# A causal mask added by TensorE matmuls instead of selected by GpSimd, with re-ordered transfers, in a ViT layer kernel

### Which function is being tuned?

```python
h = einsum('bnf,fh->bnh', patches(x, 16), tok_W)              # 196 tokens of 768 -> 256
z = layernorm(h)
q, k, v = low-rank projections of z, 16 heads of 16; 8 of the 16 entries of q and k are rotated (RoPE)
scores = einsum('bhqd,bhkd->bhqk', q, k) / sqrt(16)
scores = where(causal, scores, -inf); att = softmax(scores)
h = h + einsum('bhqk,bhkd->bhqd', att, v).reshape(b, t, 256) @ Wc
z = layernorm(h)
h = h + gelu(z @ bw1.T + b1) @ bw2.T + b2                     # bw = mean(|w|) * sign(w)
```

### Which lines change?

After the change a matmul of the identity with a bf16 matrix `later_bf` (0 on and below the diagonal of allowed pairs, -1e30 elsewhere) writes the mask into PSUM ahead of the scores, which are then accumulated on it; the exponentials of the masked entries are zero, and GpSimd's selects and their semaphore are gone. `weigh` waits for the exponentials themselves. Beside it:

- q's 12 transfers into its stack are issued as soon as q's parts are there, ahead of k's; ScalarE writes the unrotated half of the first bf16 part straight from PSUM, and VectorE only the rotated half.
- The copies `h_new` to `h_next` to `h_now` on ScalarE give way to a store to DRAM and a load from it.
- ScalarE normalises the tokens of the first layernorm, from a scale and a shift, instead of VectorE.
- The load of the next x is issued behind those of the softmax shares and the maxima instead of ahead of them.
- VectorE divides by the softmax sums (`divide`) ahead of `finish`, and the last part of k and some of the statistics are spread over the pass.

```diff
 def scores_t(c, i):
+    bank = far_banks[unit % 3][:, 0:2 * T]
+    pe.matmul(bank.rearrange("k (h q) -> k h q", h=2)[:, :, 0:P], w["ident_bf"][:, :],
+              w["later_bf"][:, :].unsqueeze(1).to_broadcast([P, 2, P]), start=True, stop=False, skip_group_check=True)
     for j in range(2):
-        mm = pe.matmul(far_banks[unit % 3][:, j * T:(j + 1) * T], k_stack[:, h, at:at + P], q_stack[:, h, at:at + T],
-                       start=True, stop=True)
+        mm = pe.matmul(bank[:, j * T:(j + 1) * T], k_stack[:, h, at:at + P], q_stack[:, h, at:at + T],
+                       start=False, stop=(j == 1), skip_group_check=True)
 def scores_t_near(c, i, front):
+    pe.matmul(near[0:keys, 0:4 * keys].rearrange("k (h q) -> k h q", h=4), w["ident_bf"][0:keys, 0:keys],
+              w["later_bf"][0:keys, 0:keys].unsqueeze(1).to_broadcast([keys, 4, keys]), start=True, stop=False, skip_group_check=True)
...
 def weigh(c, i, front):
-    pe.wait_ge(masked_done.sem, masked_done.count(c, 2 * i + 2))
+    pe.wait_ge(exp_far.sem, exp_far.count(c, 2 * i + 2))
+    pe.wait_ge(exp_near.sem, exp_near.count(c, i + 1))
...
 # SyncE, body
-    if prefetch:
-        load_x(c + 3, c + 2)
     if ffn:
         spread_shares(c - 1)
     if attend:
         load_guard(c)
+    if prefetch:
+        load_x(c + 3, c + 2)
+    if ffn:
+        load_h(c - 1)
+    if front:
+        store_h(c + 1)
     if late:
         store(c - 2)
 # SyncE, load_stack
-    for i, made in enumerate((part0_done, part1_done, part2_done)):
-        value = known(sp, made.all(n))
+    for side, stack in ((0, q_stack), (1, k_stack)):
+        for i, made in enumerate((part0_done, part1_done, part2_done)):
+            value = known(sp, made.count(n, side + 1))
...
 # ScalarE
+    if m % 2 == 0:
+        act.copy(part[0][:, m, :], qk_banks[m % 2][:, 0:N]).then_inc(plain_done.sem, 1)
     act.copy(qk[:, m, :], qk_banks[m % 2][:, 0:N]).then_inc(qk_ready.sem, 1)
...
-    move_to_now(c)
-    move_to_next(n)
+    if tok:
+        normalise_front(m)      # at the end of the pass, behind the gelus
 # VectorE, body
+    if ffn:
+        divide(b)
     if late:
         finish(c - 2)
-    if ffn:
-        divide(b)
     swap, times_tables ...
-    for side in range(2):
-        rotate(n, side)
-        split_qk(n, side)
+    rotate(n, 0)
+    split_qk(n, 0)
+    middle_part(n, 0)
+    last_part(n, 0)
+    rotate(n, 1)
+    split_qk(n, 1)
     if ffn:
         residual(b)
...
+        middle_part(n, 1)
...
     if ffn:
         split_turned(1, b)
+        last_part(n, 1)
     if tok:
-        normalise(0, m, h_new)
+        shift_front(m)
 # GpSimd, body
-    for i in range(G):
-        mask(c, i)
```

More of the change, by code:

```diff
@@ L79, in vit_layer @@
         ident = sb("ident", [P, P])
-        ident_bf, mask_bf = sb("ident_bf", [Q, Q], BF16), sb("mask_bf", [Q, 4 * Q], BF16)
+        ident_bf, mask_bf = sb("ident_bf", [P, P], BF16), sb("mask_bf", [Q, 4 * Q], BF16)
+        later_bf = sb("later_bf", [P, P], BF16)
         minus_half = sb("minus_half", [Q, TILES])
@@ L111, in prepare_weights @@
         ones = sb("ones", [P, 1])
-        mask = sb("mask", [Q, 4 * Q])
+        mask, later = sb("mask", [Q, 4 * Q]), sb("later", [P, P])
         folded = [ctx.enter_context(nc.psum_tensor(f"folded{i}", [P, 512], FP32)) for i in range(6)]
@@ L152, in _ @@
                                    pattern=[[sign, P]], channel_multiplier=-sign).then_inc(ident_done, 1)
+            pool.memset(later[:, :], 0.0).then_inc(ident_done, 1)
+            pool.wait_ge(ident_done, 4)
+            pool.affine_select(out=later[:, :], in_=later[:, :], compare_op=ALU.is_ge, fill=MASKED, base=0,
+                               pattern=[[1, P]], channel_multiplier=-1).then_inc(ident_done, 1)
             for count, half in enumerate(halves):
@@ L205, in _ @@
                               apply_absolute_value=True).then_inc(sum_done, 1)
-            dve.wait_ge(ident_done, 3)
-            dve.tensor_copy(w["ident_bf"][:, :], w["ident"][0:Q, 0:Q]).then_inc(prep_done, 1)
+            dve.wait_ge(ident_done, 5)
+            dve.tensor_copy(w["later_bf"][:, :], later[:, :]).then_inc(prep_done, 1)
+            dve.tensor_copy(w["ident_bf"][:, :], w["ident"][:, :]).then_inc(prep_done, 1)
             dve.tensor_copy(w["mask_bf"][:, :], mask[:, :]).then_inc(prep_done, 1)
@@ L234, in _ @@
             dve.tensor_scalar(w["alpha2"][:, :], mean2[:, :], 1.0 / HID, None, ALU.mult).then_inc(prep_done, 1)
-            dve.wait_ge(prep_done, 2 + 3 + 2 + len(parts) + 1)
+            dve.wait_ge(prep_done, 2 + 4 + 2 + len(parts) + 1)
 def there(chunk):
@@ L257, in run_chunks @@
     table_probe = sb("table_probe", [Q, 1])
-    h_new, h_next, h_now, h1 = (sb("h_new", [Q, TILES, D]), sb("h_next", [Q, TILES, D]),
-                                sb("h_now", [Q, TILES, D]), sb("h1", [Q, TILES, D]))
+    h_new, h_now, h1 = sb("h_new", [Q, TILES, D]), sb("h_now", [Q, TILES, D]), sb("h1", [Q, TILES, D])
+    h_kept = nc.dram_tensor("h_kept", (CHUNKS, Q, TILES, D), FP32).ap()
+    shift0 = sb("shift0", [Q, TILES])
     stats = [sb(f"stats{i}", [Q, TILES, 6]) for i in range(2)]
@@ L305, in run_chunks @@
     tok_done, h_ready = event("tok_done", 2), event("h_ready", 2)
-    in_next, in_now = event("in_next", 1), event("in_now", 1)
+    h_stored, h_loaded = event("h_stored", DMA), event("h_loaded", DMA)
+    shift_done = event("shift_done", 1)
     stats_done = [event(f"stats_done{i}", TILES) for i in range(2)]
@@ L316, in run_chunks @@
     swapped_done, times_done, rope_done = event("swapped_done", 2), event("times_done", 4), event("rope_done", 2)
+    plain_done = event("plain_done", 2)
     part0_done, rest_done, part1_done, part2_done = (event("part0_done", 2), event("rest_done", 2),
@@ L327, in run_chunks @@
     exp_far, exp_near = event("exp_far", 2 * G), event("exp_near", G)
-    masked_done, pv_done, o_ready = event("masked_done", 2 * G), event("pv_done", G), event("o_ready", QUADS)
+    pv_done, o_ready = event("pv_done", G), event("o_ready", QUADS)
     y_loaded = event("y_loaded", 8 * DMA)
@@ L423, in load_stack @@
                 sp.wait_ge(near_done.sem, value1)
-            for i, made in enumerate((part0_done, part1_done, part2_done)):
-                value = known(sp, made.all(n))
[L426 to L430, removed]
+            for side, stack in ((0, q_stack), (1, k_stack)):
+                for i, made in enumerate((part0_done, part1_done, part2_done)):
+                    value = known(sp, made.count(n, side + 1))
+                    plain = known(sp, plain_done.count(n, side + 1))
+                    sp.wait_ge(const_done.sem, CONSTS)
+                    sp.wait_ge(made.sem, value)
+                    sp.wait_ge(plain_done.sem, plain)
+                    for r in range(len(COMBOS)):
+                        if COMBOS[r][side] != i:
                             continue
@@ L434, in load_stack, with store_h, load_h @@
                             sp.dma_start(stack[rows, :, :], part[i][:, 2 * side + rotary, :]).then_inc(stack_loaded.sem, 16)
+        def store_h(m):
+            dst = h_kept[m] if isinstance(m, int) else h_kept[bass.ds(sp.snap(m), 1)].rearrange("a q t d -> (a q) t d")
+            value = known(sp, h_ready.all(m))
+            sp.wait_ge(const_done.sem, CONSTS)
+            sp.wait_ge(h_ready.sem, value)
+            sp.dma_start(dst, h_new[:, :, :]).then_inc(h_stored.sem, 16)
+        def load_h(b):
+            src = h_kept[b] if isinstance(b, int) else h_kept[bass.ds(sp.snap(b), 1)].rearrange("a q t d -> (a q) t d")
+            value = known(sp, h_stored.all(b))
+            added = known(sp, h1_ready.all(b - 1)) if there(b - 1) else 0
+            sp.wait_ge(const_done.sem, CONSTS)
+            sp.wait_ge(h_stored.sem, value)
+            if there(b - 1):
+                sp.wait_ge(h1_ready.sem, added)
+            sp.dma_start(h_now[:, :, :], src).then_inc(h_loaded.sem, 16)
         def store(b):
@@ L459, in _ @@
         load_stack(0, -1)
+        store_h(0)
         body(0, ffn=False, late=False)
@@ L577, in scores @@
             diagonal = bank.rearrange("q (h k) -> q h k", h=len(heads))[:, :, keys - Q:keys]
-            pe.matmul(diagonal, w["ident_bf"][:, :], w["mask_bf"][:, 0:len(heads) * Q].rearrange("q (h k) -> q h k", h=len(heads)),
+            pe.matmul(diagonal, w["ident_bf"][0:Q, 0:Q], w["mask_bf"][:, 0:len(heads) * Q].rearrange("q (h k) -> q h k", h=len(heads)),
                       start=True, stop=False, skip_group_check=True)
@@ L628, in scores_t_near @@
                     pe.wait_ge(qk_ready.sem, qk_ready.all(c + 1))
+            keys = KEYS[1]
+            pe.matmul(near[0:keys, 0:4 * keys].rearrange("k (h q) -> k h q", h=4), w["ident_bf"][0:keys, 0:keys],
+                      w["later_bf"][0:keys, 0:keys].unsqueeze(1).to_broadcast([keys, 4, keys]), start=True, stop=False, skip_group_check=True)
             for j in range(4):
                 h = 4 * quad + j
```

(94 more changed lines are left out.)

### What did one profiled run look like?

How to read it: one execution, slowest core, us unless ns; L and a number is a source line. 1 busy time by engine, 2 the same in 40 slices (tenths; PEclk the granted TensorE clock), 3 DMA queues, 4 the chain that set the end, 5 groups by cost and what they waited for, 6 DMA issues and landing times.

```text
span 1894.3 us, 49096 instructions
## 1 busy us (share of the span) xinstructions
PE 1674.9 (88%) x16544; PEld 1515.6 (80%) x16544; DVE 1586.1 (84%) x3270; ACT 977.8 (52%) x1917; POOL 616.1 (33%) x647
## 2 busy tenths in 40 slices
PE   5668999999999999999999999999999999999774
PEld 5657888888888888888888888888888888888664
DVE  5667888889888988898899888988988888889853
ACT  0223556555545665555556655555665455555541
POOL 1223234333323442333234333322443333232210
PEclk9878999999999999999999999999999999999987
DMA  5223333232333323223333232233323223322201
GB/s 193 73 64 90 105 96 93 73 89 79 91 104 95 94 77 96 80 81 98 104 92 90 79 92 82 83 104 104 88 77 94 86 78 96 104 70 72 75 25 32
DMA packets 163663, 165.57 MB, mean 87 GB/s; under 512 B 30910, under 2 KB 158496, under 8 KB 158752
## 3 DMA queue, kind: packets, MB, share of 16 engines
q1 hardware_dynamic: 163616, 164.94, 29.7%
HBM read 59.31 MB, written 13.65 MB: 39 GB/s over the span
## 4 chain that ended last, share of the span: by engine, by line
DVE 25%; SPq 25%; PE 21%; DMA 16%; issue 9%; ACT 1%; DVEq 0%; POOL 0%; POOLq 0%; ACTq 0%
SPq L434 22%; DMA g<-shares 7%; PE dense L698 6%; DMA k_stack<-part 5%; DMA shares<-sums 4%; DVE qk L1061 4%; DVE turned L1057 3%; DVE part L1070 3%; DVE part L1076 2%; PE score L582 2%; DVE qk L1072 2%; PE far L582 2%; DVE part L1074 2%; SPq L412 2%; DVE qk L1056 2%
## 5 line engine op out<-in xcount | busy, mean ns | idle before, releaser
L1205 POOL TENSOR_SCALAR_AFFINE_SELECT e_far<-e_far 128x512 f32<-128x512 f32 x256 | 184.9, 722 | 623.0 <-ACT e_far L863 622.0
L495 PE MATMUL dense<-tok_hi,x_hi 128*98 128x256 f32 x768 | 223.4, 291 | 29.9 <-DVE h L1010 20.3
L1197 POOL TENSOR_TENSOR x_lo<-x_raw,x_hi 128x1176 fp32r<-128x1176 f32 x62 | 173.3, 2815 | 223.4 <-ACT x_hi L802 223.4
L1025 DVE TENSOR_REDUCE negmax<-score 98x2 f32<-98x392 f32 (+1 forms) x384 | 202.4, 554 | 30.8 <-PE score L582 29.8
L495 PE MATMUL dense<-tok_hi,x_lo 128*98 128x256 f32 x768 | 217.1, 283 | 0.0
L495 PE MATMUL dense<-tok_lo,x_hi 128*98 128x256 f32 x768 | 216.8, 282 | 0.0
L698 PE MATMUL dense<-g_hi,sign 128*128 128x392 f32 x512 | 215.9, 422 | 0.2
L1025 DVE TENSOR_REDUCE negmax<-far 98x2 f32<-98x392 f32 (+1 forms) x384 | 201.4, 558 | 10.5 <-PE far L582 6.8
L863 ACT ACTIVATE e_far<-far 128x392 f32<-128x392 f32 x352 | 166.3, 501 | 82.1 <-PE far L614 82.1
L1211 POOL TENSOR_SCALAR_AFFINE_SELECT e_near<-e_near 68x272 f32<-68x272 f32 x256 | 203.9, 796 | 0.0
L873 ACT ACTIVATE xn<-dense,b,alpha 128x392 f32<-128x392 f32 x64 | 43.3, 677 | 284.2 <-PE dense L698 284.2
(11 more groups left out here) (168 smaller groups left out, 5006.6 us busy)
## 6 DMA issues: line engine op xcount, KB each, us to landing
x_raw<-x_in SPq DMA_DIRECT2D x32, 1176.0 KB, 5.3
q_stack<-part SPq DMA_DIRECT2D x384, 98.0 KB
k_stack<-part SPq DMA_DIRECT2D x384, 98.0 KB
g<-o_sums SPq DMA_DIRECT2D x256, 49.0 KB, 2.2
g<-shares SPq DMA_DIRECT2D x128, 98.0 KB
y_out<-h SPq DMA_DIRECT2D x32, 392.0 KB
sums<-o_sums SPq DMA_DIRECT2D x128, 6.1 KB, 1.9
q_stack<-guard SPq DMA_DIRECT2D x96, 12.2 KB, 2.7
```

The costliest lines, as they stand in the source:

```text
L495: mm = pe.matmul(dense[t // 2][0:Q, (t % 2) * D:(t % 2 + 1) * D], a[:, k, t * Q:(t + 1) * Q], b[:, k, :], start=(i == 0), stop=(i == len(s ...
L1025: dve.tensor_reduce(negmax[:, heads, 2 * image + qt], max_banks[f % 4][0:Q, 0:count * keys].rearrange("q (h k) -> q h k", h=count), AX.X, ...
L1197: pool.tensor_tensor(x_lo[:, at, :], x_raw[:, at, :], seen(x_hi[:, at, :]), ALU.subtract).then_inc(x_lo_done.sem, 1)
L1205: pool.affine_select(out=tile, in_=tile, compare_op=ALU.is_ge, fill=0.0, base=0, pattern=[[0, 4], [1, P]], channel_multiplier=-1).then_inc ...
```

### How fast was the old version?

| | |
|---|---|
| median of 3 runs | 1897.29 us (1889.53 to 1899.89) |
| profiled execution | 1896.68 us, span 1894.3 us |
| one pass of the steady loop | 54.2 us (977.0 to 1031.2) |
| busy in that pass | TensorE 50.36, VectorE 48.26, ScalarE 30.52, GpSimd 19.10 us |
| busy over the span | TensorE 1674.9 (88%), VectorE 1586.1 (84%), ScalarE 977.8 (52%), GpSimd 616.1 us (33%) |
| the selects on GpSimd | 256 of 722 ns for `e_far`, 256 of 796 ns for `e_near` |
| TensorE's idle time put down to them | 6.0 + 8.5 us over the span |
| granted TensorE clock, steady loop | 1.00 of full speed |

### Faster or slower?

About level: a run takes 0.43% more time than it did.

The changed kernel takes 1901.71 us (median of 12 runs, 1898.09 to 1909.27), the kernel before 1893.74 us on the same chips. The ratio is 1.0043, with a 95% interval of 1.0029 to 1.0056: about 8 us slower. The profiled execution after took 1898.09 us, its span is 1896.4 us.

The account below looks back on a forecast made before the run. TensorE bounds the loop; 1.1 - 1.5 - 0.5 = -0.9 us a pass, less 0.3 us for collisions leaves -0.6, times 32 about -19 us, with a few more from the ramps: 1875 us, range 1840 to 1915.

Parts of the forecast that it names:

- who bounds the loop: Whole pass: TensorE is the limit, busy for 50.36 of 54.2 us, its idle time a few joins.
- a mask's price: Attention scores on TensorE: a masking matmul of 392 columns costs 0.17 us, all of them about 2.7 us a pass.
- the absorbed part: Attention stage: 1.6 of the masking matmuls' 2.7 us hide in TensorE's slack beside the exponentials, leaving +1.1 us a pass.
- the normalised tiles and the divided y, together about 1.5 us: TensorE's waits for VectorE: with the residual (0.4 us, more on average), these two bring a gain of 1.5 us a pass.
- VectorE slowed by GpSimd, and its limit as a gain: Rotation and splits: GpSimd's selects cost VectorE about 5 us a pass; removing them pays only where TensorE waits for it.
- the stack load: Ahead of the scores: loading earlier saves 0.5 of TensorE's 1.3 us wait, since row maxima still follow the last gelu.
- The strongest rival: Tokens' matmuls: `finish` behind `divide` waits for late shares, TensorE stalls 1.5 us a pass, about 1925 us; slower overall had 0.24.
- new collisions: Whole pass, place not named: an allowance of 0.3 us a pass, taking the gain from 0.9 to 0.6 us.

### Why was the prediction wrong?

**Outcome.** The forecast was 1875 us and faster. The measured 1901.7 us lie inside the range of 1840 to 1915 us, but the kernel is 0.4% slower than before instead of 1% faster.

**Main cause.** The masking matmuls cost as much on TensorE as the selects had cost on GpSimd. With neither of them, and all else as before, the kernel takes 1830.3 us (its output is then wrong, since nothing masks the scores). The selects bring it to 1891.9 us in the runs beside it, the masking matmuls alone to 1892.2 us (ratio 0.9998 to the kernel before). The price has moved from a wait behind a slowed VectorE to work on the engine that bounds the loop. In the changed kernel, too, the masking matmuls cost 61.9 us. The six kernels in one table (us):

| | order and transfers as before | re-ordered |
|---|---|---|
| nothing masks | 1830.3 | 1839.8 |
| selects on GpSimd | 1893.7 | 1853.4 |
| masking matmuls | 1892.2 | 1901.7 |

**Right: who bounds the loop, and a mask's price.** The prediction had TensorE as the engine that bounds the loop and priced the masks at 2.7 us of it a pass. A mask adds 0.12 us, 2.8 us a pass. Taking the masks out of the changed kernel gave 61.9 us back.

**Right in kind, short in size: the absorbed part.** The prediction took 1.6 of the 2.7 us as hidden in the attention stage and 1.1 as seen. The stage grew by 1.53 us (1.45 in the mean of 28 passes). With the masks alone taken out it is 9.53 us instead of 11.39, so 1.86 of the 2.8 us are seen, and 0.33 us of that was offset by the waits for the selects that went. This misses some 0.4 us a pass, or 11 to 14 us.

**The step that failed: "the normalised tiles and the divided y, together about 1.5 us".** TensorE waited for VectorE at the residual addition, and the prediction added two more such waits, for the normalised tiles and for y, to a gain of 1.5 us a pass. In the loop only the residual gave anything: 0.63 us in the pass shown, 0.95 us in the mean of 28 passes. The 1.5 us are what the three totals of the kernel before give when all are divided by its 32 passes (20.3 + 16.1 + 11.9 = 48.3 us), but the list of waits over the whole kernel has them as follows:

```profile
PE dense L495 <- DVE h L1010: 20.3, 25, 2.0
PE dense L512 <- DVE xn L993: 16.1, 3, 7.2
...
PE dense L669 <- DVE y_lo L1091: 11.9, 1, 11.9
```

The second number is how often: three waits and one. All four stand behind 1740 us, in the last passes, where little is in flight, and only the residual (25 times) is a wait of the loop. The count was there to be read. Against the mean this misses 0.55 us a pass, or 18 us, which is nearly the whole forecast gain of 19 us; against the pass shown it is 0.9 us.

**Right: VectorE slowed by GpSimd, and its limit as a gain.** The prediction had VectorE slowed while GpSimd selects, by about 5 us a pass, but not itself the limit, so that only TensorE's waits for it would pay. The same cast took 1.26 and 0.57 us before, and 0.57 and 0.56 us after; VectorE's busy time fell by 245 us. With the selects left out and nothing else changed, TensorE's waits for the residual and for the stack load vanish, so the slowdown had caused them. The Trainium skill, SBUF — State Buffer, section Who interferes with whom, says that a VectorE instruction with two SBUF inputs or in a two-port mode and a GpSimd instruction that reads SBUF exclude each other, and that `tensor_reduce` never takes part. The trace agrees: casts and sums of two tiles grew by 0.6 to 0.8 us each, about one select of `e_far` (0.63 us). The row maxima took 0.56 us beside GpSimd's split of x and 0.55 us apart from it; they read PSUM, so no run here shows whether it is their operation or the place of their input that spares them.

**Near: the stack load.** The prediction gave 0.5 of the 1.3 us that TensorE waited for it, since the maxima follow the last gelu. Measured were -1.36 us ahead of the scores and +0.75 us behind them, together -0.61 (-0.68 in the mean of 28 passes). With row maxima over half the keys the stage from the first scores to the turn of the maxima fell by 0.84 us to 15.21, as much as it had grown, so the row maxima on VectorE are what had taken the gain back; the gelu and splits ahead of them were not tested.

**What the prediction did not see: both halves of the change remove the same waits.** The re-ordering alone makes the kernel 2.0% faster (1853.4 us); the mask alone already removes the waits for residual and stack (all stages of its pass within 0.05 us of the whole change). So the re-ordering found nothing left and cost 9.5 us with the masks and 9.5 us with nothing that masks. Most of the 9.5 us lie in one stage, from the turn of the maxima to the transposed scores. With the masks, its mean over 28 passes is 7.72 us re-ordered and 7.51 us in the old order, and the whole pass differs by the same 0.21 us. With nothing that masks, it is 7.76 and 7.52 us, of 0.27 us for the pass. That is 6 to 7 us of the 9.5. In that stage `finish` now stands behind `divide`, which waits for the shares, and where these are late the tokens' matmuls on TensorE are late too. A pass of the changed kernel shows it:

```profile
502.34 0.98 DVE L1137 TENSOR_TENSOR g<-g 128x784 f32<-128x784 f32 x1 [1.19 <-DMA g<-shares]
...
504.94 1.28 DVE L1161 TENSOR_TENSOR h<-dense,h 98x512 f32<-98x512 f32 x2
```

```profile
505.68 0.36 PE L528 MATMUL dense<-tok_hi,x_hi 128*98 128x256 f32 x1 [0.53 <-DVE h L1161]
```

The first of the two additions of `finish` ends at 505.6, and TensorE starts right behind it. With the mask alone in the old order VectorE waits longer for the shares (23.9 us against 14.9 from 220 to 1700 us), but TensorE never for `finish`. No run put `finish` back alone, so this rests on the traces, and the rest of the 9.5 us was not isolated.

**The strongest rival** (`finish` behind `divide` stalls the tokens for 1.5 us a pass, 1925 us) came about in small: 0.23 us a pass in the mean, in 16 of 28 passes, and nothing in the others. It was to come if the shares landed less than some 2 us sooner. In the pass shown they landed about 2.5 us sooner: counted from the turn of the maxima, after 4.30 us before the change and within 1.83 us after it. The 0.3 us a pass set aside for new collisions is of this size.

**The sum again, by what was measured** in the mean of 28 passes: +1.45 for the attention stage, -0.95 for the residual, -0.68 for the stack load, +0.23 for the tokens behind `finish`: +0.05 us a pass, where the forecast had 1.1 - 1.5 - 0.5 + 0.3 = -0.6. That the time still fell inside the range is owed to its width.

### What carries over to other kernels?

Before work is moved from a side engine to the one that bounds the loop, measure the kernel with the work left out altogether: the 62 us between 1830 and 1892 us were the most that any way of masking could return in the old order, and the re-ordered kernel with the selects kept got 40 of them without a single further matmul. When two changes are joined, ask whether they remove the same wait; run each alone, since the second may have nothing left to gain. And a total of waits counts for the loop only if its number of times is near the number of passes.

### What was not expected of the hardware?

- The exclusion works both ways, and it is inside the selects' own times. By the means the smaller select is the dearer one: 796 ns for 68x272 float32 and 722 ns for 128x512. The first two rows, beside VectorE's casts and sums, say the same. But the last two, from the end of the kernel before, have no VectorE instruction beside them, and there the smaller takes 0.43 us and the larger 0.64 us. Of the 256 small selects 38 took less than 0.45 us, the others 0.75 or 1.16 us.

```profile
1001.34 0.64 POOL L1205 TENSOR_SCALAR_AFFINE_SELECT e_far<-e_far 128x512 f32<-128x512 f32 x1 [18.00 <-ACT e_far L863]
1001.92 0.75 POOL L1211 TENSOR_SCALAR_AFFINE_SELECT e_near<-e_near 68x272 f32<-68x272 f32 x1
...
1813.52 0.64 POOL L1205 TENSOR_SCALAR_AFFINE_SELECT e_far<-e_far 128x512 f32<-128x512 f32 x1 [32.34 <-ACT e_far L863]
1814.11 0.43 POOL L1211 TENSOR_SCALAR_AFFINE_SELECT e_near<-e_near 68x272 f32<-68x272 f32 x1
```

- Even a doubled load of masks on TensorE was not seen in full: 2.8 us more of matmuls a pass lengthened the attention stage by 2.31 us (11.39 to 13.70), though TensorE was busy for 11.23 of its 11.4 us with one set. A busy row has the pipeline's latency in it, so a full row of busy time can still hold slack.
